# Products with the values in four pieces of up to 51 columns, another order of the decoder's group, and the block between experts and decoder in quarters

## The diff under test

`ah` is a new part of the T layer. `ah` number 3b+q multiplies the probabilities of four heads (quad q = 0, 1, 2) of batch b with V; the last quad stays in `av b`, which fills the bank for VectorE. Every product now has the columns of its head and of up to two heads beyond it inside the same half of 8 heads (51 columns, fewer at the end of a half); what it writes beyond its head is overwritten by the later quads. The number of products stays at 1024. `SHORT_ORDER` has the new parts and another order throughout (the lists are cut here). In the block between, the layer norm goes in quarters of 8 batches: ScalarE normalises the first three quarters (as scale and shift), VectorE the last, and each quarter is stored on its own. The decoder's SyncE issues its first load of x3 ahead of the loads of its weights.

```diff
@@ -87,6 +87,10 @@
 
         turn = self.fills.next()
         return self.banks[(self.fills.k - 1) % len(self.banks)], turn + self.per
+
+    def next_fill(self):
+
+        return self.banks[self.fills.k % len(self.banks)], self.fills.base + (self.fills.k + 1 + self.per)
 
     def drain(self):
 
@@ -1142,13 +1146,14 @@
     HC = HID // P
     HD = ins["L1_xattn_Wq"].shape[2]
     HP = P // HD
-    HB = B // 2
+    QB = B // 4
     LN2 = 0.6931471805599453
     su = Space(nc, ctx, "change")
     inv = su.sbuf("inv", [S, B])
-    norms = [Norm(su, f"_{h}", HB) for h in range(2)]
+    norms = [Norm(su, f"_{h}", QB) for h in range(4)]
+    shift, shifted = su.sbuf("shift", [S, 3, QB]), su.sem("shifted")
     held, stored = su.sem("held"), su.sem("stored")
-    norm_step = Steps(su.sem("norm_step"), 8 + 2 * (HB + HB))
+    norm_step = Steps(su.sem("norm_step"), 8 + 2 * B)
 
     rows = {n: su.sbuf(f"{n}_rows", [P, DC, D]) for n in ("Wk", "Wv", "Wr", "Wcr")}
     wck_rows, wcv_rows = su.sbuf("wck_rows", [P, HC, D]), su.sbuf("wcv_rows", [P, DC, HID])
@@ -1180,8 +1185,8 @@
     jobs += [(weights.lin_wT[:, c, :], [quant["xs"][:, r, c * P:(c + 1) * P] for r in range(DC)], (lin_ready, 1)) for c in range(DC)]
     turning = Turning(nc, ctx, su, ident, jobs)
 
-    def half(h):
-        return slice(h * HB, h * HB + HB)
+    def quarter(h):
+        return slice(h * QB, h * QB + QB)
 
     with nc.Block() as block:
         @block.sync
@@ -1190,10 +1195,10 @@
                 sp.dma_start(destination, source).then_inc(lin_loaded, 16)
             for destination, source in loads:
                 sp.dma_start(destination, source).then_inc(loaded, 16)
-            for h in range(2):
-                sp.wait_ge(norms[h].ready, HB)
-                sp.dma_start(x3[half(h)].rearrange("b s d -> s b d"), X2[:, half(h), :]).then_inc(stored, 16)
-            sp.wait_ge(stored, 2 * 16)
+            for h in range(4):
+                sp.wait_ge(norms[h].ready, QB)
+                sp.dma_start(x3[quarter(h)].rearrange("b s d -> s b d"), X2[:, quarter(h), :]).then_inc(stored, 16)
+            sp.wait_ge(stored, 4 * 16)
 
         @block.tensor
         def _(pe):
@@ -1211,10 +1216,17 @@
             nc.scalar.activation(w_tweak[:, :, :], w_tanh[:, :, :], ACT.Exp, scale=0.5 * LN2).then_inc(tweaks, 1)
             nc.scalar.activation(weights.act_tweak, act_tanh[:, :], ACT.Exp, scale=0.5 * LN2).then_inc(tweaks, 1)
             turning.ring.open(act)
-            make_rstd(nc, act, norms[0], 0)
-            turning.move(act, 0, HC)
-            make_rstd(nc, act, norms[1], 0)
-            turning.move(act, HC, len(jobs))
+            turns = (0, 7, 13, 19)
+            for h in range(3):
+                make_rstd(nc, act, norms[h], 0)
+                act.wait_ge(shifted, h + 1)
+                for b in range(QB):
+                    x = X2[:, h * QB + b, :]
+                    nc.scalar.activation(x, x, ACT.Identity, scale=norms[h].rstd[:, b:b + 1], bias=shift[:, h, b:b + 1]
+                                         ).then_inc(norms[h].ready, 1)
+                turning.move(act, turns[h], turns[h + 1])
+            make_rstd(nc, act, norms[3], 0)
+            turning.move(act, turns[3], len(jobs))
 
         @block.vector
         def _(dve):
@@ -1230,13 +1242,17 @@
             norm_step.done(dve, nc.vector.tensor_reduce(weights.of_parity, weights.of_head.rearrange("p (h a) -> p a h", a=2), AX.X, ALU.add))
             norm_step.done(dve, nc.vector.tensor_scalar(weights.of_parity, weights.of_parity, -float(HD) ** -0.5, None, ALU.mult))
             norm_step.done(dve, nc.vector.reciprocal(inv[:, :], mixed[:, :, D]))
-            for h in range(2):
-                for b in range(h * HB, h * HB + HB):
+            for h in range(4):
+                for b in range(h * QB, h * QB + QB):
                     norm_step.raised(nc.vector.scalar_tensor_tensor(X2[:, b, :], mixed[:, b, 0:D], inv[:, b:b + 1], X2[:, b, :],
                                                                     ALU.mult, ALU.add))
                 norm_step.settle(dve)
-                take_moments(nc, dve, norms[h], norm_step, lambda engine: engine.sem_inc(held, 1), X2[:, half(h), :])
-                if h == 0:
+                take_moments(nc, dve, norms[h], norm_step, lambda engine: engine.sem_inc(held, 1), X2[:, quarter(h), :])
+                if h < 3:
+                    dve.wait_ge(norms[h].rstd_ready, 1)
+                    nc.vector.scalar_tensor_tensor(shift[:, h, :], norms[h].moments[:, :, 0], -1.0, norms[h].rstd[:, :],
+                                                   ALU.mult, ALU.mult).then_inc(shifted, 1)
+                if h == 1:
                     dve.wait_ge(tweaks, 4)
                     step.start(0)
                     fp4_scale(nc, dve, step, lin_w, quant["p2"], blocks["amax"][:, :, :], blocks["power"][:, :, :], w_tweak[:, :, :],
@@ -1246,8 +1262,7 @@
                     fp4_round(nc, dve, step, quant["xs"][:, :, :], quant["p2"][:, :, :], quant["rounded"][:, :, :])
                     nc.vector.tensor_tensor(by_block(quant["xs"]), by_block(quant["rounded"]), spread(blocks["scale"]), ALU.mult
                                             ).then_inc(lin_ready, 1)
-            for h in range(2):
-                normalise(nc, dve, norms[h], 0, X2[:, half(h), :], X2[:, half(h), :])
+            normalise(nc, dve, norms[3], 0, X2[:, quarter(3), :], X2[:, quarter(3), :])
 
         @block.gpsimd
         def _(pool):
@@ -1360,20 +1375,20 @@
 
 
 SHORT_ORDER = (
-    "R.statA0 R.statA1 R.normA T.keep R.rstdA T.ctx2 T.k1 T.s0 R.xaT0 R.xaT1 T.s1 R.mix0 T.e0 R.mix1 T.k2 R.change0 "
-    "T.e1 T.pt0 T.e2 T.s2 R.scan_max0 T.pt1 R.mix2 R.kvr0 R.kvr1 T.e3 R.scan_max1 R.kvr2 R.rec0 R.kvr3 T.e4 R.rec1 "
-    "R.kvr4 R.rec2 R.kvr5 T.pt2 T.pt3 R.soft_r T.s3 T.pt4 T.av0 R.exp_decay T.load2 R.scan_sum0 T.e5 R.scan_sum1 "
-    "R.log_sum T.e6 T.s4 T.e7 R.rec3 R.rec4 T.catT0 T.pt5 T.load3 T.e8 R.rec5 T.wo0 T.v2 T.rstdD0 T.v1 R.rec6 R.rec7 "
-    "T.statD0 R.exp_quad T.pt6 R.rec8 R.rec9 T.normD0 R.rec10 T.scale0 T.xs0 T.s5 R.rec11 R.scan_aa0 R.scan_aa1 "
-    "T.clip0 R.rec12 T.pt7 R.load1 T.pt8 T.e9 R.rec13 R.rec14 R.rec15 T.e10 T.ctx3 T.av1 T.e11 R.log_den T.pt9 R.ctx0 "
-    "R.rec16 T.quant0 R.rec17 T.pt10 R.exp_cost T.k3 T.catT1 R.wr0 T.xqT0 R.rstdB R.wr1 R.statB0 T.pt11 R.statB1 T.v3 "
...
+    "R.statA0 T.ctx2 R.statA1 R.rstdA T.s0 R.normA T.keep T.e0 T.e1 T.k1 T.s1 R.xaT0 R.xaT1 T.k2 T.pt0 T.e2 R.mix0 "
+    "T.s2 R.mix1 T.pt1 T.ah0 R.mix2 T.e3 T.pt2 R.scan_max0 R.kvr0 R.scan_max1 R.kvr1 R.rec0 R.rec1 R.kvr2 R.kvr3 T.e4 "
+    "T.load2 R.rec2 R.kvr4 R.change0 R.kvr5 T.ah1 T.s3 T.pt3 R.soft_r R.exp_decay T.ah2 T.e5 R.scan_sum0 R.log_sum "
+    "T.v1 R.scan_sum1 T.av0 T.ctx3 T.load3 T.s4 R.rec3 R.rec4 T.e6 T.catT0 T.e7 R.rec5 T.k3 R.rec6 T.pt4 R.rec7 R.rec8 "
+    "R.rec9 T.wo0 T.statD0 R.rec10 T.pt5 T.normD0 T.rstdD0 T.scale0 T.pt6 R.exp_quad T.xs0 T.e8 R.rec11 R.scan_aa0 "
+    "T.ah3 T.ah4 T.pt7 T.clip0 R.scan_aa1 T.e9 T.ah5 R.rec12 R.log_den T.v2 T.av1 T.v3 R.rec13 R.rec14 R.exp_cost "
+    "R.rec15 T.pt8 R.rec16 T.quant0 R.ctx0 R.rec17 T.s5 T.catT1 T.xqT0 T.e10 R.wr0 R.statB0 T.pt9 T.e11 R.wr1 R.statB1 "
+    "R.normB T.lin0 R.rstdB T.s6 T.wo1 R.xbT0 R.xbT1 T.pt10 T.pt11 T.ah6 T.e12 T.statE0 T.statD1 R.change1 R.remix0 "
+    "T.ah7 R.remix1 T.ah8 R.ctx1 T.pt12 T.rstdE0 T.e13 T.av2 R.kc0 T.rstdD1 R.kc1 R.kc2 R.gate0 T.normD1 R.kc3 R.kc4 "
...
 ).split()
 
 
@@ -1538,7 +1553,9 @@
                         first = g * G + start
                         return slice(first, first + size) if isinstance(g, int) else bass.ds(first, size)
 
-                    if name == "statA" and j == 0:
+                    if name == "statA" and j == 0 and isinstance(g, int) and g == 0:
+                        pass
+                    elif name == "statA" and j == 0:
                         sp.wait_ge(to_dve.moved, done(to_dve, "vc1", g - 1))
                         after_first(sp, norm_c.moments_ready, g, g * G)
                         sp.dma_start(x3_in[:, :, :], x3[where(0, G)].rearrange("b s d -> s b d")).then_inc(x3_loaded, 16)
@@ -1547,6 +1564,7 @@
                         sp.dma_start(ctx_rows[:, j % 2, :, :].rearrange("p t d -> p (t d)").unsqueeze(1),
                                      ins["ctx_1024"][where(j, 1), 0:KEYS].rearrange("b (p t) d -> p b (t d)", p=ROWS)).then_inc(ctx_loaded[j % 2], 16)
 
+                sp.dma_start(x3_in[:, :, :], x3[0:G].rearrange("b s d -> s b d")).then_inc(x3_loaded, 16)
                 for c in range(DC):
                     for n, tile in (("Wq", xq), ("Wk", xk), ("Wv", xv)):
                         sp.dma_start(tile[:, c, :].rearrange("p (h e) -> p h e", h=HEADS),
@@ -1568,6 +1586,15 @@
                     for n, tile in enumerate(tiles):
                         last = nc.tensor.transpose(bank[0:tile.shape[1], n * rows:(n + 1) * rows], tile, ident[0:rows, 0:rows])
                     last.then_inc(ring.full, 1)
+
```

(29 more changed lines are left out.)

## The computation

```python
x = _layernorm(x + _L0_ffn_ref(x, L0_ffn_phi, L0_ffn_W, L0_ffn_b))          # experts, then the block between
x = _layernorm(x + _L1_attn_ref(x, ...))                                     # recurrence ("R" parts)
x = _layernorm(x + _L1_xattn_ref(x, ctx_1024, ctx_1024, mask_B_ik0, ...))    # attention ("T" parts)
x = _layernorm(x + _L1_ffn_ref(x, weight, bias, delta_w, delta_act))         # quantised linear ("T" parts)

def _L1_xattn_ref(queries, keys, values, valid_lens, Wq, Wk, Wv, Wo):        # H = 16, HD = 16
    ...
    scores = where(pos > valid_lens, -1e6, q @ k.T / sqrt(HD))
    attn = softmax(scores, axis=-1)
    out = einsum('bhqk,bhke->bhqe', attn, v)                                 # the products with V
    return concat_heads(out) @ Wo
```

## The kernel as it stood

| what | us |
|---|---|
| median of three runs | 3080.85 |
| the profiled execution's own time | 3094.24 |
| its span | 3092.2 |
| TensorE busy, products / weight loads | 2650.3 / 2151.0 |
| VectorE / ScalarE / GpSimd busy | 1751.4 / 1244.7 / 387.2 |
| products with V (L1675), 1024 of them, busy | 143.8 |
| products of 448 columns over the channels (L1577), 448 of them, busy | 193.1 |
| one normalisation of a batch in the block between (VectorE, L1102) | 0.40 |
| mean granted clock of TensorE over the span, of full speed | 0.887 |

### Profiler output for the unedited kernel

The page is one execution under the profiler, slowest core; times in us unless marked ns, Lnnn a source line. Parts: engine busy times, 40 slices in busy tenths (PEclk is TensorE's granted clock), DMA queues, the critical chain, the costliest instruction groups (busy, mean ns, idle before and its releaser), DMA issues. The chain is left out here.

```text
span 3092.2 us, 48875 instructions
## 1 busy us (share of the span) xinstructions
PE 2650.3 (86%) x14958; PEld 2151.0 (70%) x14958; DVE 1751.4 (57%) x3811; ACT 1244.7 (40%) x2877; POOL 387.2 (13%) x278
## 2 busy tenths in 40 slices
PE   6888888849999999999999996258888889888886
PEld 3666666549888888888888885136666666666665
DVE  1322233245666666666666665537676776767754
ACT  2333322234444444444444441225454454544543
POOL 0000000121111111111111110011121211112110
PEclk9999999879999999999999998577977878788786
DMA  5222222002232322222222223300000000000000
GB/s 145 64 65 64 64 64 58 29 24 65 73 86 77 82 76 76 76 76 76 76 76 76 76 75 101 67 4 14 16 5 14 7 16 16 5 14 7 18 8 7
DMA packets 170853, 157.93 MB, mean 51 GB/s; under 512 B 32866, under 2 KB 164460, under 8 KB 170764
## 3 DMA queue, kind: packets, MB, share of 16 engines
q1 hardware_dynamic: 166668, 153.29, 18.8%
q10 hardware_dynamic: 4096, 3.67, 0.4%
HBM read 82.44 MB, written 7.34 MB: 29 GB/s over the span
## 5 line engine op out<-in xcount | busy, mean ns | idle before, releaser
L899 PE MATMUL experts_bank<-experts_w,experts_slotsT 128*128 128x256 f32 x2048 | 480.2, 380 | 0.8 <-DMA experts_bias<-in_L_ffn_b 0.8
L899 PEld LDWEIGHTS experts_bank<-experts_w,experts_slotsT 128*128 128x128 f32 x2048 | 383.1, 190 | 52.8 <-DMA experts_bias<-in_L_ffn_b 1.2
L1043 DVE SCALAR_TENSOR_TENSOR mixed<-mixed,experts_rescale,experts_bank 112x257 f32<-112x257 f32 x512 | 234.2, 475 | 228.0 <-PE experts_bank L909 227.7
L868 PE MATMUL experts_bank<-experts_phi,x2T 128*112 128x128 f32 x2048 | 251.8, 278 | 46.0 <-DMA experts_phi<-in_L_ffn_phi 32.0
L909 PE MATMUL experts_bank<-experts_y,experts_combineT 128*112 128x257 f32 x1024 | 285.4, 384 | 3.7 <-DMA experts_y<-experts_y_mixed 1.9
L868 PEld LDWEIGHTS experts_bank<-experts_phi,x2T 128*112 128x112 f32 x2048 | 242.2, 181 | 54.4 <-issue 34.9
L879 PE MATMUL experts_bank<-experts_dispatch,X 112*128 112x128 f32 x2048 | 260.0, 278 | 3.9 <-POOL experts_dispatch L1058 3.9
L879 PEld LDWEIGHTS experts_bank<-experts_dispatch,X 112*128 112x128 f32 x2048 | 254.9, 194 | 11.5 <-POOL experts_dispatch L1058 4.2
L1058 POOL TENSOR_TENSOR experts_dispatch<-experts_dispatch,experts_factors 112x1024 f32<-112x1024 f32 x48 | 112.0, 2364 | 1030.6 <-DVE experts_factors L1017 1030.6
L1034 DVE TENSOR_TENSOR experts_y_mixed<-experts_bank,experts_bias 128x512 f32<-128x512 f32 x256 | 176.1, 688 | 114.6 <-PE experts_bank L899 101.2
L923 ACT ACTIVATE experts_slotsT<-experts_bank 128x512 f32<-128x512 f32 x256 | 152.8, 597 | 175.0 <-PE experts_bank L879 175.0
(11 more groups left out here) (310 smaller groups left out, 4452.5 us busy)
## 6 DMA issues: line engine op xcount, KB each, us to landing
experts_y<-experts_y_mixed SPq DMA_DIRECT2D x1024, 64.0 KB, 2.0
experts_w<-in_L_ffn_W SPq DMA_DIRECT2D x16, 1024.0 KB, 5.5
attn_key_scale<-in_x SPq DMA_DIRECT2D x32, 448.0 KB, 9.0
attn_ctx_rows<-in_ctx SPq DMA_DIRECT2D x8, 1500.0 KB
experts_bias<-in_L_ffn_b SPq DMA_DIRECT2D x16, 512.0 KB, 6.3
attn_bias<-in_fside_BxSxS SPq DMA_DIRECT2D x8, 656.2 KB, 19.2
short_ctx_rows<-in_ctx SPq DMA_DIRECT2D x32, 128.0 KB, 2.1
attn_x_in<-in_x SPq DMA_DIRECT2D x8, 448.0 KB, 11.1
```

What stands on the lines that cost most here:

```text
L868: last = nc.tensor.matmul(bank[0:S, i * SLOTS:(i + 1) * SLOTS], x2T[:, k, b * S:(b + 1) * S], phi[:, k, :], start=(k == 0), stop=(k == DC ...
L899: last = nc.tensor.matmul(bank[:, i * D:(i + 1) * D], slotsT[:, k, (2 * pair + i) % HELD, n, :], w[:, n, k, :], start=(k == 0), stop=(k == ...
L1043: nc.vector.scalar_tensor_tensor(sums, sums, rescale[:, j:j + 1], outs.banks[j % 2][0:S, 0:D + 1], ALU.mult, ALU.add).then_inc(outs.moved, 1)
```

## On the chip

New time over old: 1.015, so slower.

The changed kernel took 3127.36 us, the median of four runs (3113.67 to 3134.34), where the kernel before took 3077.60, the median of four (3069.35 to 3090.86): a ratio of 1.015, with a 95% interval of 1.0129 to 1.0171. It is slower. Its profiled execution took 3113.67 us, with a span of 3112.2; that is the fastest of the four. The profiled execution of the kernel before took 3094.24 us, more than any of its four, so the two traces lie 19 us apart where the medians lie 50.

A forecast was written before the change was run, and what follows sets the result against it. TensorE was taken to bound the decoder, at a granted clock of only 0.84. From 3081 us, 45 (clock), 10 (order) and 20 (block between) came off, giving 3006; the forecast was 3005 us, between 2945 and 3060.

The forecast's parts named there:

- The new order, taken at 10 us for the better: Decoder: pieces can start behind each turn of probabilities rather than behind the last; 10 us gained.
- The clock, right in kind: Decoder: a third of about 330 us at the half level returns to full speed, 110 us needing 55; 45 us off the end.
- 51 columns per product cost nothing: Decoder's products with V: more columns cost little, since they run beside the weight load, 104 ns at the high level.
- wide products hold the clock up: Decoder: products with V, in four pieces among wide products, should pull the clock down less often.
- the products with V were taken for the place where the clock gives way: Decoder: granted clock 1.00 in the 8 us before a run of 32 products, 0.54 in the 8 us with it.
- The products themselves: Decoder's 1024 products with V: up to 37 ns gained each against their mean of 141, counted within the 45 us.
- The block between, 20 us: Chain with nothing beside it, ahead of the decoder: earlier load, smaller last store and shared normalisations gain 20 us together.
- the early load: Seam before the decoder: first load of x3 goes out at 1965 instead of 1974 us, statistics start 9 us earlier.
- the smaller last store: Block between: last store took 10 us for a half; a quarter should take 5.
- the shared normalisation: Block between: ScalarE takes over 24 of 32 normalisations of 0.4 us, 6 us taken as gained.
- The way to the other side that was named: Decoder: wider products add 33 us, clock stays, new order brings 20 us of waits; ends at 3114 us; slower given 0.05.

## Afterwards

### Why the prediction was wrong

The forecast was 3005 us, between 2945 and 3060; the kernel took 3127, slower by 1.5%. The main cause of the slowdown is the new order of the decoder's parts. With the new block between and the wide products but the old order the kernel took 3073.6 us, and in runs beside it 3126.5 with the new order (each batch's products with V in one run; in four pieces, as changed, 3127.4): 53 us, while the rest of the change together gained 12 us against 3085.7 before. With 17 columns the new order with its pieces cost 37 us (3092.0 and 3129.1), so some 16 of the 53 are the gain of the wide columns that the new order lost. A turn, below, is one pass of the decoder's loop over a group of four batches. Term by term:

- **The new order, taken at 10 us for the better: this step failed, and its sign.** It was argued from what one part gains by starting behind its own turn of probabilities, without asking what all other parts lose by standing elsewhere. The split into pieces brought nothing that the runs can tell (3126.5 us in one run, 3127.4 in four), and the moves around it cost 53 us. In the traces the five steady turns took 129.8 us on average with the old order and the wide products, and 135.8 with the new order. Of these 6.0 us, 3.9 are idle time of TensorE (21.0 and 24.9 us a turn) and 2.1 its own longer work (108.8 and 110.9). With the new order and each batch's products in one run it was 136.9 us, of which 23.9 idle and 113.0 work, so both have a share, and which is larger differs between the two. Part of the way it happens is shown inside the changed kernel: one of its turns took 130.1 us and its neighbour 136.5, with the same instructions, and the long one ran 16 us in which TensorE was nearly full (15.4 us) at a granted clock of 0.59 and 0.56, the short one at 1.00, which is 6.8 us. Even the good turn of the new order is no shorter than one of the old. Which moves in the order do it is open: only its first half new, the kernel took 3094.7 us, only its second half new, 3097.7, so each half costs 21 to 24 us by these medians (16 to 18 by the ratios to the kernel before) and no single place was found.
- **The clock, right in kind, and half the size.** That 51 columns per product cost nothing held: 104 ns each at full clock, as with 17. That wide products hold the clock up held with the old order: with the one line on the columns different, the mean clock of a steady turn was 0.85 and not 0.81. The forecast let 110 us of decoder return from the half level to the full one, which TensorE does in 55, and took 45 of them off the end. Measured, 54 us returned (466 and 412 us at the half level over the whole decoder), TensorE's work fell by 23 us (910.5 and 887.4), and 18 came off the end by the medians (3092.0 and 3073.6), 13 in the traces. So what was taken to return was twice too much; of the work that was saved, the share that reached the end by the medians, 18 of 23, is about the 45 of 55 that was forecast. One reason for the size is in the trace of the kernel before: the products with V were taken for the place where the clock gives way, but only 15 of its 48 falls in the decoder come while they run, and only 86 of the 465 us at the half level pass in them. The 51 columns cut the falls that come there from 17 to 8. The products themselves were busy 7 us less (136.4 and 129.3), where up to 38 were forecast. With the new order the work fell by 18 us (913.9 and 896.3), and by the medians 2 came off the end (3129.1 and 3127.4). And TensorE bounds the decoder less than its 176 busy of 200 us seemed to say: of the 4.0 us that it worked less in a steady turn with the old order (112.8 and 108.8), the turn gave 2.0 (131.8 and 129.8), the rest went into its waits.
- **The block between, 20 us.** The trace shows 15.5 us at the seam, from 66.0 to 50.5 us between the first division and the decoder's first statistics: 9.0 by the early load, where 9 were forecast, 3.9 by the smaller last store, where 5 were, and 2.6 by the shared normalisation, where 6 were. But a gain ahead of a loop came off the end only if the loop ran as before, and it did not: with the block between alone, the decoder's instructions unchanged, the kernel took 3091.2 us against 3087.9. Its steady turns took about 133.5 and 129.3 us alternately, where the kernel before had 129.7 each time; in the traces the seven turns gave back 13.6 us and what follows them 4.8 of the 19.7 by which the decoder began earlier.
- **The way to the other side that was named**, wider products that cost their columns and an order that brings 20 us of waits, had the right suspect in its second half at less than half its size (20 us of 53), and the wrong one in the first: the columns cost nothing.

TensorE's half level is its 1.2 GHz and its full level 2.4 GHz. The same decoder instructions took 129.7 us a turn in one kernel, at a mean clock of 0.80, and 133.5 and 129.3 alternately, at 0.80 and 0.84, in another that entered the loop some 20 us earlier. The Trainium skill says in "TensorE: Matmul & The Clock Gate", Part 1, "What's actually happening", that the clock is set by how busy the engine has been recently, and that the monitor runs free of the kernel, so that the same kernel can have a different number of slow products at its start, depending on the phase. The traces here fit this, inside a loop. That the phase is what differs is a reading; no run here shifted it alone.

### What to carry to other kernels

Where a software-pipelined loop has its busiest engine at 85 to 90% and another at 70%, count on a part of what a faster busiest engine saves: here 4 us less work of TensorE in a turn shortened the turn by 2. An order of parts that holds on every engine is a change of its own, and here it cost more than all the rest gained; measure it alone, with the local improvement put into the old order, before taking both. And where an engine's granted clock moves between two levels, ask in which stretches it is low: at low clock beside a wait it costs nothing, at low clock in a stretch where the engine is full it costs its whole length.

### What the runs showed of the hardware that was not expected

- A loop can settle into one repeating pattern of granted clock or another with the same instructions: turns of 129.7 us five times over in the kernel before, 133.5 and 129.3 us alternately with the same decoder instructions behind another block, and 130.1 us once among turns of 136 to 139 in the changed kernel. Of a start 19.7 us earlier, 13.6 us were gone by the end of the loop's seven turns.
- With 51 columns in place of 17 behind each weight load, at the same 104 ns each and in the old order, the mean granted clock of a steady turn went from 0.80 and 0.84 alternately to 0.86 and 0.84, and TensorE's work in the decoder fell from 910.5 to 887.4 us. Columns that took no time of their own came with a higher clock.
